# Adding the causal mask of two score sets on VectorE, and a reordering of gates, copies and transposes

**Profile.** One profiled execution on the slowest core, in us unless ns is written; L12 is line 12 of the kernel. 1 busy time (PEld: TensorE's weight loads), 2 busy tenths in 40 slices (PEclk: granted clock), 3 DMA queues, 4 the chain that ended last, 5 costly groups with the idle time before them and its releaser, 6 DMA issues.

```text
span 260.4 us, 5810 instructions
## 1 busy us (share of the span) xinstructions
PE 243.2 (93%) x2348; PEld 173.4 (67%) x2348; DVE 156.4 (60%) x347; ACT 94.2 (36%) x208; POOL 62.7 (24%) x91
## 2 busy tenths in 40 slices
PE   8999999999999999999998999998799899999980
PEld 4776877788777869986657887887576244444440
DVE  0157879946785477687789765877623235444451
ACT  1152675534101869802758343105100122222230
POOL 8100000020001047631000001294620472222224
PEclk9999999999999999999999999999999999999998
DMA  6960000049800510029700001996244331000000
GB/s 228 370 273 0 3 5 3 3 164 430 376 2 0 196 48 0 3 56 395 306 3 3 6 3 26 383 350 132 56 122 123 85 99 35 15 14 11 15 17 12
DMA packets 10345, 28.45 MB, mean 109 GB/s; under 512 B 2300, under 2 KB 7552, under 8 KB 8656
## 3 DMA queue, kind: packets, MB, share of 16 engines
q1 hardware_dynamic: 8256, 24.48, 26.0%
q0 software_dynamic: 1056, 2.23, 3.1%
q10 hardware_dynamic: 1008, 1.38, 1.5%
HBM read 25.26 MB, written 3.28 MB: 110 GB/s over the span
## 4 chain that ended last, share of the span: by engine, by line
PE 70%; DVE 16%; ACT 5%; issue 4%; POOL 3%; POOLq 1%; DVEq 0%
PE ps L1654 11%; PE ps L1381 7%; PE ps L1580 5%; PE ps L1408 5%; PE ps L1681 4%; PE ps L1587 4%; PE ps L1233 4%; PE ps L1199 4%; PE ps L1311 3%; PE ps L1292 3%; DVE small L846 3%; DVE soft L854 2%; PE ps L1261 2%; PE ps L1280 2%; PE ps L1670 2%
## 5 line engine op out<-in xcount | busy, mean ns | idle before, releaser
L1654 PE MATMUL ps<-ex,soft 128*64 x64 | 30.4, 599 | 1.1 <-ACT soft L732 1.1
L1656 PE MATMUL ps<-ex,soft 128*64 128x512 f32 x64 | 30.4, 599 | 0.0
L1580 PE MATMUL ps<-hT,sh 128*128 128x288 f32 x64 | 16.7, 412 | 2.6 <-DVE big L1063 2.6
L1292 PE MATMUL ps<-cst,soft 128*128 128x128 f32 x128 | 17.6, 279 | 1.5 <-ACT ex L567 0.5
L1182 DVE SCALAR_TENSOR_TENSOR big<-big,ps 128x512 f32<-128x512 f32 (+1 forms) x9 | 5.6, 627 | 20.9 <-ACT big L739 20.9
L1654 PEld LDWEIGHTS ps<-ex,soft 128*64 128x64 f32 x64 | 8.0, 136 | 13.8 <-issue 13.0
L750 ACT ACTIVATE oT<-ps 128x512 f32<-128x512 f32 (+1 forms) x9 | 4.9, 550 | 32.9 <-PE ps L1670 32.7
L1292 PEld LDWEIGHTS ps<-cst,soft 128*128 128x128 f32 x128 | 13.7, 140 | 4.6 <-ACT late L582 2.6
L1311 PEld LDWEIGHTS ps<-ex,late 128*64 128x64 f32 x512 | 15.6, 138 | 1.4 <-issue 1.4
L1311 PE MATMUL ps<-ex,late 128*64 128x34 f32 x512 | 16.5, 225 | 0.0
L582 ACT ACTIVATE late<-ps 128x288 f32<-128x288 f32 x32 | 13.0, 410 | 9.2 <-PE ps L1292 8.7
(11 more groups left out here) (210 smaller groups left out, 542.7 us busy)
## 6 DMA issues: line engine op xcount, KB each, us to landing
ex<-in_experts SPq DMA_DIRECT2D x8, 1536.0 KB, 10.7
w_sb<-in_w SPq DMA_DIRECT2D x2, 1024.0 KB, 7.0
ex<-in_patches SPq DMA_DIRECT2D x6, 288.0 KB, 6.0
sh<-in_shared SPq DMA_DIRECT2D x1, 1536.0 KB, 6.9
slot_in<-late SPq DMA_DIRECT2D x8, 128.5 KB, 13.9
soft<-slot_in SPq DMA_DIRECT2D x8, 128.5 KB, 2.3
sh<-in_w_fc SPq DMA_DIRECT2D x1, 1024.0 KB, 7.4
ex<-in_w_proj SPq DMA_DIRECT2D x1, 1024.0 KB, 6.9
```

What stands on the lines that cost most here:

```text
L1292: last = tr(into[:, j * P:(j + 1) * P], soft[:, n % 2, 2 * t:2 * t + 2, :].rearrange("p a b -> p (a b)"), ident)
L1580: last = mm(ps[:, up_bank(i, g), 0:HALF], sh[:, at + k * INNER + m * P:at + k * INNER + (m + 1) * P], hT[:, k, cols(H)], start=(k == 0), s ...
L1654: mm(into[0:PART, :], xsT[:, s % 2, k, 0:PART], ex[:, bass.ds(expert[s] * EW + begin, INNER)], start=(k == 0), stop=(k == DC - 1))
L1656: last = mm(into[PART:SLOT, :], xsT[:, s % 2, k, PART:SLOT], ex[:, s * EW + begin:s * EW + begin + INNER], start=(k == 0), stop=(k == DC - 1))
```

**Old kernel.**

| what | value |
|---|---|
| time, median of 3 | 262.17 us |
| profiled execution, its own time | 262.14 us |
| its span in the trace | 260.4 us |
| granted TensorE clock, mean | 0.996 |
| TensorE busy | 243.2 us (93%) |
| VectorE busy | 156.4 us (60%) |
| ScalarE busy | 94.2 us (36%) |
| GpSimd busy | 62.7 us (24%) |

**Reference program.**

```python
h = patchify(images) @ W_proj.T + b_proj + pos
# layer 0: grouped attention, 16 heads of 16, 4 key heads, causal
scores = where(mask, -1e30, q @ k.T * SCALE);  h = ln(h + silu((softmax(scores) @ v) @ W1.T) @ W2.T)
h = ln(h + ternary_ffn(h))                     # relu squared, hidden 1024
# layer 1: 16 heads, causal
scores = where(allowed, q @ k.T / sqrt(16), -inf);  h = ln(h + (softmax(scores) @ v) @ Wout)
# mixture: 8 experts, the best one per token, and a shared expert
x = ln_w_b(h); routed = sigmoid(max(logits)) weighted expert[argmax(logits)](x)
h = ln(2 * h + routed + shared(x))
```

**Change tried.** In sets 2, 3, 6 and 7 TensorE makes no mask products. VectorE adds the mask as it moves the scores to SBUF, in two halves, and then takes the maximum and subtracts it there, half by half. The banks are free for the next set after the additions. The diff also moves the following: the scale reduction of the first ternary weight behind the third set's normalization; the third set's head transposes on TensorE ahead of the last values (in both layers); shared gate 3 ahead of the slot computation on VectorE and shared gate 4 into it; the second slot's token copy on ScalarE ahead of the first slot's tanh; and the eight opening products on blank data write four banks rather than one.

```diff
@@ -230,6 +230,7 @@
         s_done = sem("s_done")
         s_sub = sem("s_sub")
         s_exp = sem("s_exp")
+        s_masked, s_max = sem("s_masked"), sem("s_max")
         ring_full = sem("ring_full")
         ring_free = sem("ring_free")
         o_done = sem("o_done")
@@ -319,6 +320,14 @@
         def third(H, m):
             return 2 + m if H == 0 else (2, 6)[m]
 
+        def masked_out(n):
+
+            return n % SETS >= 2
+
+        def masked_sets(n):
+
+            return sum(masked_out(i) for i in range(n))
+
         def halves(s):
 
             return 2 if s == SLOTS - 1 else 1
@@ -739,8 +748,8 @@
                 nc.scalar.activation(mids[:, s % 2, :], bank(1 + 2 * (s % 2)), ACT.Tanh, scale=0.5).then_inc(th_done, 1)
 
             tokens_out(0)
+            tokens_out(1)
             gate_tanh(0)
-            tokens_out(1)
             for s in range(SLOTS):
                 if s >= 2:
                     act.wait_ge(y_done, s - 1)
@@ -843,6 +852,23 @@
 
             def scores_max(n):
                 dve.wait_ge(s_done, n + 1)
+                if masked_out(n):
+                    dve.wait_ge(ring_full, ring[("p", n - 2, 3)] + 1)
+                    causal = const("causal").unsqueeze(1).unsqueeze(1).to_broadcast([P, 2, 8, SEQ])
+                    done = 2 * masked_sets(n)
+                    for h in range(2):
+                        V.tensor_tensor(soft[:, n % 2, 16 * h:16 * h + 16, 0:SEQ].rearrange("p (g h) j -> p g h j", g=2),
+                                        ps[:, 2 * h:2 * h + 2, 0:8 * SEQ].rearrange("p g (h j) -> p g h j", j=SEQ),
+                                        causal, ALU.add).then_inc(s_masked, 1)
+                    for h in range(2):
+                        part = slice(16 * h, 16 * h + 16)
+                        x = soft[:, n % 2, part, 0:SEQ]
+                        dve.wait_ge(s_masked, done + h + 1)
+                        V.tensor_reduce(smax[:, part], x, AX.X, ALU.max).then_inc(s_max, 1)
+                        dve.wait_ge(s_max, done + h + 1)
+                        V.tensor_tensor(x, x, smax[:, part].unsqueeze(2).to_broadcast([P, 16, SEQ]),
+                                        ALU.subtract).then_inc(s_sub, 1)
+                    return
                 link(V.tensor_reduce(smax.rearrange("p (g h) -> p g h", g=4),
                                      ps[:, 0:4, 0:8 * SEQ].rearrange("p g (h j) -> p g h j", j=SEQ), AX.X, ALU.max))
                 if n >= 2:
@@ -894,11 +920,10 @@
                 scores_norm(n0)
                 scores_max(n0 + 2)
                 scores_norm(n0 + 1)
-                if layer == 0:
-                    ternary_scale(fc_nat, fc_half, fc_nhalf, fc_scale, "fc")
                 scores_max(n0 + 3)
                 scores_norm(n0 + 2)
                 if layer == 0:
+                    ternary_scale(fc_nat, fc_half, fc_nhalf, fc_scale, "fc")
                     for b in range(3):
                         fc_block(b)
                     first_gate(0)
@@ -1100,6 +1125,7 @@
             dve.wait_ge(score_t, 1)
             V.tensor_scalar(score[0:TILE, :], score[0:TILE, :], 1.0, 0.5, ALU.add, ALU.mult).then_inc(score_ready, 1)
             shared_gate(2)
+            shared_gate(3)
 
             dve.wait_ge(route_done, 3)
             dve.wait_ge(ohot_ready, 1)
@@ -1128,6 +1154,7 @@
                                         ALU.add))
             link(V.scalar_tensor_tensor(first[0:TILE, :], npart[0:TILE, :], 1.0, first[0:TILE, :], ALU.min, ALU.mult))
             V.tensor_tensor(posi[0:TILE, :], posf[0:TILE, :], first[0:TILE, :], ALU.add).then_inc(pos_ready, 1)
+            shared_gate(4)
 
             link(V.tensor_tensor(send, sstart, nslot, ALU.add))
             ws = wk[:, :].rearrange("p (s e) -> p s e", e=EXPERTS)
@@ -1135,7 +1162,7 @@
                                  send.unsqueeze(1).to_broadcast([P, SLOTS, EXPERTS]), ALU.is_ge))
             link(V.tensor_reduce(eslot, ws, AX.X, ALU.add))
             V.tensor_scalar(eint[:, :], eslot, float(EXPERTS - 1), None, ALU.min).then_inc(pos_ready, 1)
-            for i in range(3, 2 * IC):
+            for i in range(5, 2 * IC):
                 shared_gate(i)
 
             def base(t):
@@ -1207,7 +1234,8 @@
                     mm(bank(into), blank[:, 0:P], blank[:], start=True, stop=True)
 
             pe.wait_ge(blank_zero, 1)
-            keep_warm(8, 0)
+            for i in range(4):
+                keep_warm(2, i)
             for k in range(PC):
                 for m in range(DC):
                     embed(0, m, k)
@@ -1267,7 +1295,12 @@
                 s = n % SETS
                 for g in range(4):
                     if n % SETS and g % 2 == 0:
-                        pe.wait_ge(s_sub, 2 * n - 1 + g // 2)
+                        if masked_out(n - 1):
+                            pe.wait_ge(s_masked, 2 * masked_sets(n - 1) + 1 + g // 2)
+                        else:
+                            pe.wait_ge(s_sub, 2 * n - 1 + g // 2)
+                    if masked_out(n):
+                        continue
                     mm(ps[:, g, 0:8 * SEQ], mask_bf[:, 0:P],
                        mask_bf[:, P:P + SEQ].unsqueeze(1).to_broadcast([P, 8, SEQ]), start=True, stop=False)
                 for r in range(2):
@@ -1280,7 +1313,7 @@
                                 last = mm(ps[64 * q:64 * q + SEQ, g, at:at + 2 * SEQ],
                                           qT[rows, c, SEQ * b:SEQ * b + SEQ],
                                           k2[rows, c if n >= SETS else 0, :, SEQ * b:SEQ * b + SEQ],
-                                          start=False, stop=(r == 1 and c == 1))
+                                          start=masked_out(n), stop=masked_out(n) or (r == 1 and c == 1))
                 last.then_inc(s_done, 1)
 
             def weights(n):
@@ -1367,10 +1400,10 @@
                 values(n0 + 2)
                 before_last()
                 weights(n0 + 3)
+                heads(n0 + 2)
                 if in_last:
                     in_last()
                 values(n0 + 3)
-                heads(n0 + 2)
 
             def down(n, H, w, src, depth, wait, chunks=(0, 1)):
```

**Estimate beforehand.** TensorE was taken to bound the kernel in all stretches the change touches. The terms summed as 262.2 + 2.9 (attention) − 3.6 (behind it) = 261.5; the forecast was 261.4 us, between 259.4 and 263.0.

**Effect.** Change in run time: -1.2%.

The kernel after the change takes 259.57 us (median of 4 runs, 259.23 to 259.75) beside 262.24 us before (4 runs): a ratio of 0.9879, 95% interval 0.9841 to 0.9917. The profiled execution took 259.23 us.

The account below looks back on a forecast made before the run.

Parts of the forecast that it names:

- the loss in attention: Both layers' attention: the masked sets and moved head transposes cost +0.6 +1.1 +0.6 +0.6 = 2.9 us.
- the waits outside attention: Behind attention: TensorE's waits of 2.55 us (fourth shared gate) and 1.06 us (second slot's copy) end, together −3.6 us.
- VectorE's longer chain: Masked sets: chain grows from 2.9 to about 4.7 us a set, losing 0.6 us in first layer, 1.1 in second.
- The strongest way to the other side: Behind routing: tokens' scatter and reload come behind the earlier TensorE, giving back 2 us; the time ends at 263.5 us.
- The moved head transposes: Third set: a 0.3 us wait in both layers, and another 0.6 us in the second, waiting for the last normalization.
- What the forecast took as fixed: Attention, both layers: the product behind the fourth set still waits until both its subtractions are done, losing the gain again.

**Why the prediction was off: the loss in attention was taken three times too large.**

The forecast was 261.4 us, hardly faster. Measured were 259.57 us, 1.2% faster than before. The mechanisms were the ones forecast, and the waits outside attention were sized right (3.6 us forecast, 3.5 measured). The failed step is a term of attention's loss, which was put at 2.9 us in all and measured 0.9 in the traces: the price of VectorE's longer chain, put at 1.7 us lost and measured at 0.2 gained.

**The main cause of the outcome was forecast, size and all.** Two reorderings outside attention make the kernel faster: the fourth and fifth shared gates go ahead of, and into, the slot computation on VectorE, which ends a wait of TensorE of 2.55 us, and the second slot's copy on ScalarE goes ahead of the first tanh, which ends one of 1.06 us. The forecast was 3.6 us for both. The kernel before has two groups of times, at about 262.05 and 264.1 us (more on them below). With these two reorderings alone in it, it takes 258.65 us, 3.4 less than its lower group, and in the two traces the stretch from the fifth shared up product to the first slot's transposes is 3.46 us shorter (28.96 before, 25.50 after).

**The scatter did not come late.** The strongest way to the other side was that the routed rows come back too late for the earlier TensorE. The first row loads are issued at 192.87 us after and 192.06 before, and TensorE takes its first slot at 196.55 with no wait. One wait of 0.19 us is all that is new there.

**The longer chain of VectorE: forecast +1.7 us over both layers, measured −0.2.** This is the term that was mis-sized. The forecast had 0.6 us lost in the first layer and 1.1 in the second, and put each masked set at 4.7 us on VectorE, for six passes of some 0.75 us. The first masked set of the second layer in the changed kernel:

```profile
144.39 1.42 DVE L860 TENSOR_TENSOR soft<-ps,cst 128x576 f32<-128x576 f32 x2 [1.02 <-PE ps L1313]
145.73 0.74 DVE L867 TENSOR_REDUCE small<-soft 128x16 f32<-128x576 f32 x1
146.51 0.76 DVE L869 TENSOR_TENSOR soft<-soft,small 128x576 f32<-128x576 f32 x1
147.18 0.75 DVE L867 TENSOR_REDUCE small<-soft 128x16 f32<-128x576 f32 x1
147.96 0.76 DVE L869 TENSOR_TENSOR soft<-soft,small 128x576 f32<-128x576 f32 x1
```

The two additions begin at 144.39 and the last subtraction ends at 148.72: 4.33 us. The passes have the forecast length (means of 750 ns for an addition, 743 for a maximum, 758 for a subtraction), and six of them sum to 4.5. But a pass that does not wait for the one ahead starts some 0.08 us before that has ended (a maximum at 147.18, where the subtraction ahead runs from 146.51 to 147.27), and one that does wait starts only 0.03 us after it (a subtraction at 147.96, the maximum ahead ends at 147.93). So 0.17 us come off the sum, where the forecast had put 0.2 on top. With two sets in a row this is 0.75 us a layer. The remaining 0.2 us a layer lies in the start of the chain and in the normalization between the sets (0.91 us from the last subtraction to the next addition), which the forecast does not list one by one. With the mask part alone in the kernel before, the first layer's chain is 0.21 us longer (the scale reduction has left it) and starts 0.62 us earlier, since TensorE makes no mask products ahead of those scores: 0.4 us gained where 0.6 lost was forecast. In the second the stretch is 0.2 us longer where 1.1 was forecast. That kernel took 1.0008 of the time of the kernel before (0.9966 to 1.0049): no change, neither the loss forecast nor the gain that 16 fewer products suggest. The same comes out where the gates are moved: with the masked sets the kernel takes 258.76 us (head transposes in their old place), without them 258.65.

The Trainium skill, "VectorE: DVE Perf Modes", in its section on the TRN2 errata, gives (N+151)/0.96 ns for an addition of two fp32 tensors, an estimate of 757 ns for 576 elements; the trace agrees, with 758 for the subtraction from SBUF and 750 for the addition from PSUM. The same section's table has a smaller fixed part for a source in SBUF than for one in PSUM (58 and 120 cycles); the trace does not show it, since the two passes differ by 8 ns the other way.

**The moved head transposes: forecast 1.2 us lost, measured 1.0 in the traces and 0.8 in the times.** This term was right in kind and nearly in size. The third set's head transposes moved ahead of the last values meet a wait for a bank (0.30 us, in the weight load's row), and in the second layer they leave TensorE with nothing to do while VectorE normalizes the last set: its wait there grew from 0.57 to 1.15 us. VectorE makes the residual's statistics ahead of that normalization, and they wait for the residual's transposes, which now stand behind the moved ones. The move cost 0.32 us in the first layer and 0.72 in the second. With the transposes put back the kernel takes 258.76 us, 0.8 us less than the changed kernel.

**The first 0.4 us.** In the two traces the changed kernel is 0.41 us ahead before it reaches attention. The eight opening products went to four banks in it, but with that edit alone the ratio was 0.9998 and the embedding as long as before (7.58 and 7.63 us). It varies from run to run (7.04 to 8.24 us in eight traces) and belongs to no edit.

**What the forecast took as fixed.** It let the product behind the fourth set wait for both subtractions, and so does the changed kernel, although the banks that the product writes are free once the masked scores are in SBUF. With the wait set for that alone, the kernel takes 258.2 us, 1.4 less, and both waits of half a microsecond are gone; 1.0 us of it can be followed in the rows.

**A second gain was not in the forecast at all: the clock.** The kernel before had two groups of times, 262.0 and about 264.1 us, the upper one in 18 of its 36 executions. Kernels that kept TensorE's wait of 2.55 us kept both groups: 6 of 10 upper with the mask part alone, 5 of 10 with four banks alone, 5 of 10 with the slot copy alone. Of the four kernels with the gates moved, none of 16 executions was in an upper group. The slot copy alone leaves the upper group in place, so it is the gates that end it. One trace of an upper execution shows TensorE idle for 2.55 us, then a granted clock of 0.56 and 0.58 for 4 us, and 24 products in 7.75 us rather than 6.06. So the moved gates also end a drop to the half clock (1.2 GHz) that came in half of the executions. By how much that helps depends on how many upper executions a sample of the kernel before holds: one of the four in the first comparison, 10 of 19 and 7 of 13 in the later ones. Against the later median of 263.7 us the 259.57 us would be a ratio of 0.984. That it is the idle time which lets the clock fall is borne out by the four kernels with the wait and the four without it, but only one trace shows the drop itself; the other three kernels with the wait were traced in executions of their lower groups, and show none.

The Trainium skill, "TensorE: Matmul & The Clock Gate", in Part 1 on the clock gate, says that the slow clock is the resting state and that activity is what lifts it; these rows agree, with 0.56 behind 2.55 us of no products.

**What to carry to other kernels.**

A chain of passes on VectorE is priced by the distance from start to start of such passes in the trace, not by the sum of their durations with a gap added to each: 0.37 us a set made 1.5 us of this forecast's error. Work taken off the busiest engine gains nothing where that engine then waits for a longer chain elsewhere; look at what the next product waits for, and whether that wait is as early as the buffers allow. When an engine waits for a result that another one could have made before a long run of small steps, put it first: that was the gain here.

**What the runs showed of the hardware that was not expected.**

- A single idle stretch of 2.55 us in a TensorE that was busy for 93% of the span was followed, in the one trace of an upper execution, by 4 us at a granted clock of 0.56 to 0.58; in other traces of the same wait the clock stayed at 1.00. Products of 128x288 took up to 687 ns rather than 406.
- The start of the kernel varies too: the 28 embedding products took between 7.04 and 8.24 us in eight traces, though all have the same eight products on blank data ahead of them. In the slowest of these traces the first four took 687 to 689 ns, like the products at the half clock; but the clock on record for that stretch is 1.00, so the reason is not shown.
- Passes of VectorE that do not wait for the one ahead overlap with it by about 0.08 us in the trace; dependent ones start about 0.03 us after it.
